# Attention: the product with the values issued in three parts instead of two

**Profile.** One profiled execution on the slowest core, in us unless ns is written; L12 is line 12 of the kernel. 1 busy time (PEld: TensorE's weight loads), 2 busy tenths in 40 slices (PEclk: granted clock), 3 DMA queues, 4 the chain that ended last, 5 costly groups with the idle time before them and its releaser, 6 DMA issues. The chain is left out here.

```text
span 793.8 us, 15036 instructions
## 1 busy us (share of the span) xinstructions
PE 700.1 (88%) x5473; PEld 394.4 (50%) x5473; DVE 623.0 (78%) x1268; ACT 485.5 (61%) x974; POOL 179.9 (23%) x263
## 2 busy tenths in 40 slices
PE   5979999999999999999999999926788798797895
PEld 3622223233333333333334999924676576585684
DVE  7779998989999898989951566434789878879874
ACT  4704787888788888878887444413354454454551
POOL 5704752000000100001010000045533523524100
PEclk9966999999999999999999999966698898989996
DMA  4661221111110101111010122100000000001000
GB/s 150 193 198 50 95 72 64 32 56 33 56 33 19 52 19 57 33 56 32 2 46 7 54 62 63 55 24 13 13 5 24 14 18 24 13 14 28 1 14 26
DMA packets 39544, 36.18 MB, mean 46 GB/s; under 512 B 5672, under 2 KB 35112, under 8 KB 39472
## 3 DMA queue, kind: packets, MB, share of 16 engines
q1 hardware_dynamic: 30816, 22.43, 9.4%
q10 hardware_dynamic: 6608, 8.61, 3.8%
q0 software_dynamic: 2048, 4.20, 1.7%
HBM read 19.09 MB, written 13.50 MB: 41 GB/s over the span
## 5 line engine op out<-in xcount | busy, mean ns | idle before, releaser
L1056 DVE TENSOR_REDUCE c_MX<-PS 128x1 f32<-128x512 f32 x512 | 318.4, 681 | 28.9 <-PE PS L922 26.8
L1030 ACT ACTIVATE PR<-PS 128x512 f32<-128x512 f32 x512 | 279.9, 608 | 72.9 <-PE PS L940 70.3
L922 PE MATMUL PS<-K,ARENA 48*128 48x512 bf16 x512 | 181.5, 399 | 10.8 <-DVE c_MX L1056 4.5
L940 PE MATMUL PS<-ARENA,K 64*128 64x512 bf16 x512 | 175.6, 388 | 0.0
L953 PE MATMUL PS<-PR,VB 128*32 128x256 f32 x2048 | 164.7, 392 | 1.8 <-ACT PR L1030 0.5
L922 PEld LDWEIGHTS PS<-K,ARENA 48*128 48x128 bf16 x512 | 43.1, 94 | 148.0 <-DVE c_MX L1056 109.2
L953 PEld LDWEIGHTS PS<-PR,VB 128*32 128x32 f32 x2048 | 41.6, 108 | 51.1 <-issue 38.6
L861 POOL CAST c_MHL<-c_MX 128x16 bf16<-128x16 f32 x32 | 6.3, 198 | 267.5 <-DVE c_MX L1056 267.4
L617 PE MATMUL PS<-b_XBT,ARENA 128*128 128x128 f32 x468 | 59.0, 276 | 0.0
L1230 POOL DMA_INDIRECT WALL<-results_sorted,d_slots x32 | 36.7, 1148 | 90.3 <-DVE d_slots L1530 81.9
L617 PEld LDWEIGHTS PS<-b_XBT,ARENA 128*128 128x128 f32 x468 | 55.4, 192 | 0.1
(11 more groups left out here) (226 smaller groups left out, 1123.7 us busy)
## 6 DMA issues: line engine op xcount, KB each, us to landing
WALL<-in_experts ACTq DMA_DIRECT2D x8, 576.0 KB, 3.8
qk_parts<-TURNS SPq DMA_DIRECT2D x8, 512.0 KB, 3.2
ARENA<-qk_parts SPq DMA_DIRECT2D x96, 32.0 KB
K<-qk_parts SPq DMA_DIRECT2D x48, 64.0 KB
tokens_sorted<-zeros ACTq DMA_DIRECT2D x1, 2496.0 KB, 11.5
b_XB<-tokens_sorted SPq DMA_DIRECT2D x39, 64.0 KB, 1.9
results_sorted<-b_YB SPq DMA_DIRECT2D x39, 64.0 KB, 1.5
VB<-V SPq DMA_DIRECT2D x8, 288.0 KB
```

Source lines behind the costliest of these rows:

```text
L922: nc.tensor.matmul(PS[:, k % TURNS, :], Q2[strip, par, r, j % PAIR, t * P:(t + 1) * P], K2[strip, par, r, :], start=True, stop=True).then_ ...
L940: nc.tensor.matmul(PS[:, SCB + k % TURNS, :], K2[strip, par, r, t * P:(t + 1) * P], Q2[strip, par, r, HEAD[i] % PAIR, :], start=True, stop ...
L1030: nc.scalar.activation(PR[:, u % 2, HEAD[j], :], PS[:, SCB + k % TURNS, :], ACT.Exp, scale=float(HD) ** -0.5).then_inc(exp_done, 1)
L1056: nc.vector.tensor_reduce(MX[:, r % 2, j, t:t + 1], PS[:, k % TURNS, :], AX.X, ALU.max, negate=True).then_inc(mx_read, 1)
```

**Timings so far.**

| | before |
|---|---|
| median of 3 runs | 794.53 us (794.26 to 796.26) |
| profiled execution, its own time | 795.55 us |
| its span | 793.8 us |
| PE busy | 700.1 us (88%) |
| DVE busy | 623.0 us (78%) |
| ACT busy | 485.5 us (61%) |
| L1056, maxima, DVE | 512 instructions, 318.4 us, mean 681 ns; idle before them 28.9 us |
| L1030, exponentials, ACT | 512 instructions, 279.9 us, mean 608 ns; idle before them 72.9 us |
| L953, product with the values, PE | 2048 instructions, 164.7 us, mean 392 ns |

**Computes.**

```python
N, S, _ = x.shape                                        # 8, 512, 128
Q = _lora_linear(x, Wq, bq, Aq, Bq).reshape(N, S, HEADS, HEAD_DIM)   # 16 heads of 8
K = _lora_linear(x, Wk, bk, Ak, Bk).reshape(N, S, HEADS, HEAD_DIM)
V = _lora_linear(x, Wv, bv, Av, Bv).reshape(N, S, HEADS, HEAD_DIM)
energy = jnp.einsum('nqhd,nkhd->nhqk', Q, K) / jnp.sqrt(jnp.float32(HEAD_DIM))
attn = jax.nn.softmax(energy, axis=-1)
out = jnp.einsum('nhqk,nkhd->nqhd', attn, V).reshape(N, S, EMBED)
return _lora_linear(out, Wo, bo, Ao, Bo)
```

**Modification.** The 512 query columns of the product with the values are cut at 160 and 336 instead of at 256. The three parts (160, 176 and 176 columns) are issued behind the second, third and fourth pair of the next unit. The waits for the exponentials and for the copy of the accumulator stand before the first part, so they too are met one pair earlier.

```diff
@@ -777,6 +777,7 @@
+    RESULT_PARTS = (0, 160, 336, S)
@@ -940,27 +941,27 @@
-            def results(n, par, u, half):
+            def results(n, par, u, part):
 
                 r, t = u // TPB, u % TPB
-                if half == 0:
+                if part == 0:
                     pe.wait_ge(exp_done, QUAD * (UNITS * n + u + 1))
                     if t == 0:
                         wait(pe, o_copied, GRP * n + r)
-                q = slice(half * S // 2, (half + 1) * S // 2)
+                q = slice(RESULT_PARTS[part], RESULT_PARTS[part + 1])
                 for j in range(QUAD):
                     k = t * VW + 9 * (QUAD * r + j)
                     mm = nc.tensor.matmul(PS[32 * j:32 * j + 32, OB, q], VB[:, par, k:k + 32], PR[:, u % 2, j, q],
-                                          start=(t == 0 and half == 0), stop=(t == TPB - 1 and half == 1))
-                if half == 1:
+                                          start=(t == 0 and part == 0), stop=(t == TPB - 1 and part == 2))
+                if part == 2:
                     mm.then_inc(pv_done, 1)
...
@@ -986,8 +987,8 @@
-                        if i >= 2:
-                            earlier_results(n, par, u, first, i - 2)
+                        if i >= 1:
+                            earlier_results(n, par, u, first, i - 1)
@@ -1010,6 +1011,7 @@
             batches(pe, body)
             results(NB - 1, 1, UNITS - 1, 0)
             results(NB - 1, 1, UNITS - 1, 1)
+            results(NB - 1, 1, UNITS - 1, 2)
```

More of the change, by code:

```diff
@@ L953, in results, with earlier_results @@
                     mm = nc.tensor.matmul(PS[32 * j:32 * j + 32, OB, q], VB[:, par, k:k + 32], PR[:, u % 2, j, q],
-                                          start=(t == 0 and half == 0), stop=(t == TPB - 1 and half == 1))
-                if half == 1:
+                                          start=(t == 0 and part == 0), stop=(t == TPB - 1 and part == 2))
+                if part == 2:
                     mm.then_inc(pv_done, 1)
-            def earlier_results(n, par, u, first, half):
+            def earlier_results(n, par, u, first, part):
                 if u > 0:
-                    results(n, par, u - 1, half)
+                    results(n, par, u - 1, part)
                 elif not first:
-                    results(n - 1, 1 - par, UNITS - 1, half)
+                    results(n - 1, 1 - par, UNITS - 1, part)
             def body(n, par, q, first, last):
```

**Outcome.** Change in run time: +3.4%.

The changed kernel takes 821.5 us (median of 4 runs, 819.22 to 823.78) against 794.4 us (median of 4): ratio 1.0336, 95% interval 1.0303 to 1.0368. It is slower, by about twice what was forecast (13 us), and lies outside the forecast range of 797 to 818 us.

A forecast was written before the change was run, and what follows sets the result against it. It took VectorE's maxima and, in units with transposes, TensorE as bounds. Work of 0.8 us per group less 0.45 us slack, plus copy wait, gave 0.35 to 0.6 us over 32 groups, 13 us taken: 807.5 us, range 797 to 818.

The forecast's parts named there:

- Both engines are near their limit: Attention phase: maxima bound the plain units, TensorE bounds those also carrying transposes; VectorE waited 0.23 us per 2.86 us unit.
- 0.13 us fixed per part and 0.10 us before it, 0.8 us per group: TensorE: a third part adds 0.13 us, plus 0.10 us where no transpose separates pair and product; 0.8 us per group.
- TensorE's slack of 0.45 us per group pays part of it: TensorE's existing waits, such as 0.3 us before a pair awaiting a maximum, offset 0.45 us per group.
- Part of the slack turns into a wait for the copy: First part, one pair earlier, is due near 230.35 us but waits for the output copy ending 230.57; no separate size.
- Shorter products serve VectorE sooner: Next maxima arrive sooner, VectorE recovers half its 0.23 us per unit, 15 us, about 780 us; chance of faster 0.10.

**Why the prediction was right in its direction and wrong in its size.**

**The main cause.** The changed kernel is slower because the third part gives TensorE a third changeover between pairs and the product in every unit, and because an earlier wait for the copy of the output keeps TensorE's old waits from paying for it. In a steady batch TensorE's own work rises from 43.1 to 46.5 us, 3.4 us, or 27 us over 8 batches. Its waits fall only from 2.5 to 2.1 us, because the first part, now one pair earlier, waits 1.43 us per batch for the copy of the previous group's output, against 0.29 us before. The batch grows by 3.02 us, from 45.63 to 48.65; over 8 batches that is 24.2 us of the 27.1 us measured. The rest fits the 3.8 us by which the second layer was longer in the profiled executions.

(A batch here is one of 8; a unit is a sixteenth of it. A pair is one product for the maxima and one product of scores. Four units are a group, whose output ScalarE copies out of its bank before the next group may start there. Own work and waits are read from the starts of TensorE's groups of instructions: what lies beyond the usual interval is a wait.)

Windows of one steady batch: the kernel before, the changed kernel, the changed kernel with the copy cut to a quarter, and the kernel with one product of 512 columns. The columns are the window, its length, then busy time and (instructions) of PE, PEld, DVE, ACT and POOL, TensorE's granted clock, DMA share and GB/s.

```profile
215.19:260.82 45.63, 44.51 (x424) 14.76 (x416) 42.01 (x77) 37.57 (x71) 2.93 (x9) 1.00 0.13 39
```

```profile
224.95:273.60 48.65, 46.91 (x548) 16.87 (x544) 43.02 (x77) 38.55 (x71) 2.92 (x9) 1.00 0.12 35
```

```profile
220.34:267.70 47.36, 46.87 (x548) 16.93 (x544) 42.30 (x77) 37.32 (x71) 2.92 (x9) 1.00 0.13 37
```

```profile
214.82:260.45 45.63, 42.78 (x292) 12.49 (x288) 41.75 (x77) 37.25 (x72) 2.93 (x9) 1.00 0.14 41
```

VectorE and ScalarE run the same 77 and 71 or 72 instructions everywhere, and the clock is at its full level of 2.4 GHz (1.00), so neither their work nor the clock explains the difference. PE's busy time rises by 2.4 us only: a pair is listed for 0.39 us although the next one starts after 0.22, so busy time covers short gaps, and the intervals between starts are the better measure.

**"Both engines are near their limit": right.** It showed on both sides. With TensorE's work raised by 3.4 us a batch became longer. With one product of 512 columns in place of the halves, TensorE's work was 2.2 us smaller than before, but a batch still took 45.63 us, and the saved time turned up as waits, 4.7 us in place of 2.5. So TensorE's work could be raised at a price and lowered without a gain. Which waits exactly hold the batch at 45.63 us, no run settled.

**"0.13 us fixed per part and 0.10 us before it, 0.8 us per group": right in size, wrong in its owner.** Own work rose by 3.4 us per batch, 0.85 us per group of four units. The intervals put the fixed time at 0.14 us, but it does not belong to the part. With three parts of which the first two stand in one block behind the third pair, the product of a unit took 1.15 us against 1.14 us for two halves, and TensorE's own work was 43.3 us per batch against 43.1 (the kernel's ratio was 1.0013, 0.9988 to 1.0037). The price is that of leaving the pairs (0.32 us in place of 0.22) and of returning to them (0.14 us). By the Trainium skill, "TensorEngine Tiling (Array Packing)", section "Key Properties", changing the tiling mode drains TensorE. The intervals agree with that: a pair is split over array rows (48 and 64 rows), the product over 32-column strips, and the fixed time appears at each change from one to the other, 0.10 us going in and 0.14 us coming back, and not between two parts in the same strips.

A pair is bf16 and the product f32, so the change of type could be the owner instead. The transpose of the maxima tells the two apart: it is bf16 like a pair, but in a 32-column strip like the product. Timeline of TensorE in the changed kernel, 236.8 to 240.1 us:

```profile
238.94 0.39 PE L923 MATMUL PS<-K,ARENA 48*128 48x512 bf16 x1
238.94 0.39 PE L941 MATMUL PS<-ARENA,K 64*128 64x512 bf16 x1
239.25 0.23 PE L933 MATMUL PS<-identb,c_MHL 128*32 128x128 bf16 x1
239.26 0.52 PE L954 MATMUL PS<-PR,VB 128*32 128x176 f32 x8
```

From the pair to this transpose, with the type kept, are the full 0.31 us; from the transpose to the product, with the type changed and the strips kept, 0.01 us. For the way back there is the kernel with two halves and only the first moved one pair earlier, where a pair follows this transpose (timeline of TensorE, 239.5 to 247 us):

```profile
240.08 0.23 PE L932 MATMUL PS<-identb,c_MHL 128*32 128x128 bf16 x1
240.24 0.39 PE L922 MATMUL PS<-K,ARENA 48*128 48x512 bf16 x1
```

The pair, of the same type, starts 0.16 us after the transpose where the product started after 0.01. So in both directions the time goes with the tiling and not with the type.

**"TensorE's slack of 0.45 us per group pays part of it": right.** The kernel before held 2.5 us of waits per batch. Of these, 1.8 us (0.45 us per group) were waits between pairs and before the maxima's transpose, and they did vanish in the changed kernel. Had nothing replaced them, a batch would have grown by about 1.6 us and the kernel by 13 us, the number forecast.

**"Part of the slack turns into a wait for the copy": the right mechanism, far too small, and this step failed.** The forecast of 807.5 us, 13 us more than before, is 0.41 us per group: 0.8 us of work, less the slack of 0.45, plus only 0.06 us for this wait. Even the upper end of its sum, 0.6 us, leaves it 0.25 us, near the 0.22 us of its own rows (product due at 230.35 us, copy over at 230.57). Measured, the wait for the copy grew by 1.14 us per batch, 0.29 us per group, and the wait before the first transpose by 0.07 us per group. Together they give back 1.4 of the 1.8 us. So the net cost was 0.76 us per group, 24.2 us over 32 groups. Of the 0.35 us by which that exceeds the forecast, 0.3 us is this term and 0.05 us the own work. What the first transpose waited for was not followed up. The second layer's share had no term in the sum.

The prediction let the product start when the copy ends. In the traces it starts 0.14 to 0.15 us after that. And the place behind the third pair had no room left: in the kernel before, three of four groups waited there for the copy already. One of them, from its timeline, 240.2 to 242.6 us:

```profile
240.92 0.59 ACT L1018 COPY c_OS<-PS 128x512 f32<-128x512 f32 x1
...
241.23 0.38 PE L922 MATMUL PS<-K,ARENA 48*128 48x512 bf16 x1
...
241.65 0.64 PE L953 MATMUL PS<-PR,VB 128*32 128x256 f32 x8
```

The copy ends at 241.51, the half starts at 241.65, 0.42 us behind its pair where 0.32 is usual. The prediction read its rows at the one group in four where a pair had waited for a maximum and the copy was over in time.

Three more kernels bear this out. With the copy cut to a quarter and the three parts in place, a batch fell by 1.29 us to 47.36 us and the kernel to 809.83 us, ratio 1.0202. With the three parts kept, but the first two together behind the third pair in the unit that opens a group, a batch took 47.10 us and the kernel 808.56 us, ratio 1.0152. With the two halves and only the first moved one pair earlier, the wait for the copy was the same 1.42 us per batch, but it took the place of other waits: the batch grew by 0.45 us, which the kernel's times do not resolve (ratio 1.0017, 0.9986 to 1.0048). Against the kernel before, the batch grew by 1.73 us with the changeovers and the short copy, by 0.45 us with the early wait in the two halves, and by 3.02 us with both: more than the sum, as both draw on the same waits.

**"Shorter products serve VectorE sooner": did not happen.** In the 280 us from 120 to 400 us VectorE waited 32.2 us with three parts, 22.2 us with two halves. With one product of 512 columns, 1.00 us long, it was busy for 41.75 us of a batch of 45.63, against 42.01 with halves. Blocks almost twice as long made it idle 0.26 us more and the batch no longer, so long products were not what held it up.

**What to carry to other kernels.**

Cut a product because something waits for its end, not to make it small: each added place where TensorE changes between tilings costs here 0.14 us in every unit and 0.10 us more where no transpose stands before the product, 0.21 us per unit on average, while eight more instructions within one block added 0.01 us to the product. When an added cost and an earlier wait both count on the same slack, book the slack once: write TensorE's batch as own work plus waits, and check for each wait whether it goes or is replaced. A buffer that ScalarE must empty before TensorE may refill it sets the earliest place for the first part, so read the end of that copy, and the 0.14 us from there to the product, against the new place before moving it, and in every group, not in one.

**What the runs showed of the hardware that was not expected.**

The second layer, which no kernel here touches, took between 270.4 and 278.2 us in the profiled executions, with a mean granted clock between 0.86 and 0.83. Windows from the end of the experts' blocks to the end of the kernel, with the columns of the windows above, for the kernel with one product of 512 columns, the kernel before and the changed kernel:

```profile
519.90:790.30 270.40, 204.77 (x1233) 164.86 (x1233) 205.90 (x455) 121.66 (x244) 93.55 (x95) 0.86 0.06 17
```

```profile
519.40:793.80 274.40, 208.61 (x1233) 167.72 (x1233) 205.33 (x455) 121.61 (x244) 92.81 (x95) 0.84 0.06 16
```

```profile
543.90:822.10 278.20, 211.84 (x1233) 170.41 (x1233) 205.76 (x455) 121.79 (x245) 93.18 (x95) 0.83 0.06 16
```

The instruction counts are equal, and PE is busy for longer where the clock was lower, up to 7.1 us. In this stage the granted clock alternates between 0.5 and 1.00 (1.2 and 2.4 GHz). Why it was lower in one execution than in another, and whether the change has a part in it, no run settled. So a change of half a per cent in the whole kernel's time says little about the attention. In the two profiled executions that is where the kernel with one product wins its time: its second layer is 4.0 us shorter, while its attention ends 0.8 us later than before. Comparing one steady batch at a clock of 1.00 avoids it.
